# Routed experts of a gated attention and mixture-of-experts block: gate and up as three rounded products

**Profiler page.** How to read it: one execution, slowest core, us unless ns; L and a number is a source line. 1 busy time by engine, 2 the same in 40 slices (tenths; PEclk the granted TensorE clock), 3 DMA queues, 4 the chain that set the end, 5 groups by cost and what they waited for, 6 DMA issues and landing times.

```text
span 709.0 us, 12719 instructions
## 1 busy us (share of the span) xinstructions
PE 651.7 (92%) x4156; PEld 542.2 (76%) x4156; DVE 431.8 (61%) x1140; ACT 338.2 (48%) x1021; POOL 360.6 (51%) x315
## 2 busy tenths in 40 slices
PE   3997899999999998999899999999999999999920
PEld 1566678887887887778788888888888888888820
DVE  0933768888888888874464645455555555455406
ACT  1145567776777677443143433443444434344410
POOL 3640111566556655783035666656566566564750
PEclk9999999999999999999999999999999999999975
DMA  9999999412211221224559999999999999999759
GB/s 252 422 343 318 335 339 341 172 49 72 74 49 53 69 73 49 83 100 146 180 138 238 255 255 234 227 226 255 247 261 264 261 235 254 248 214 253 142 84 324
DMA packets 89786, 144.21 MB, mean 203 GB/s; under 512 B 8081, under 2 KB 63729, under 8 KB 89329
## 3 DMA queue, kind: packets, MB, share of 16 engines
q1 hardware_dynamic: 62352, 108.58, 48.4%
q0 software_dynamic: 23472, 30.65, 23.1%
q10 hardware_dynamic: 3888, 4.04, 1.7%
HBM read 78.58 MB, written 64.65 MB: 202 GB/s over the span
## 4 chain that ended last, share of the span: by engine, by line
PE 86%; DVE 4%; DMA 3%; issue 2%; ACT 2%; POOL 1%; SPq 0%; POOLq 0%; ACTq 0%
PE SC L890 25%; PE A L911 8%; PE A L910 8%; PE A L695 8%; PE bank L743 6%; PE SC L712 5%; PE A L731 4%; PE bank L811 4%; PE SC L718 3%; PE SC L833 3%; PE A L848 2%; PE bank L631 1%; PE bank L632 1%; DMA w_q<-wkcq 1%; PE bank L770 1%
## 5 line engine op out<-in xcount | busy, mean ns | idle before, releaser
L464 POOL DMA_INDIRECT y<-yo_all,home x131 | 201.9, 1542 | 157.1 <-ACT yo_all L599 65.7
L890 PE MATMUL SC<-xnT_all,w_o 128*128 128x256 f32 (+3 forms) x876 | 190.1, 369 | 0.0
L890 PEld LDWEIGHTS SC<-xnT_all,w_o 128*128 128x128 f32 (+1 forms) x876 | 150.8, 187 | 19.9 <-issue 0.3
L599 ACT ACTIVATE yo_all<-A,chosen 128x256 f32<-128x256 f32 x192 | 77.1, 472 | 88.3 <-PE A L911 88.3
L426 POOL DMA_INDIRECT xbuf<-xrow,slot_row x96 | 95.6, 996 | 27.3 <-issue 26.8
L1192 DVE TENSOR_TENSOR kvT_all<-xnT_all,SC 128x384 f32<-128x384 f32 x64 | 35.5, 555 | 121.0 <-PE SC L890 121.0
L528 ACT ACTIVATE probs<-SC,negmax 128x128 f32<-128x128 f32 x256 | 89.8, 417 | 8.2 <-DVE negmax L992 8.2
L1130 DVE COPY xnT_all<-bank 128x384 f32<-128x384 f32 x128 | 65.4, 553 | 30.3 <-PE bank L811 30.2
L910 PE MATMUL A<-w_o,kvT_all 128*128 128x256 f32 x274 | 81.6, 379 | 1.4 <-ACT yo_all L599 1.4
L911 PE MATMUL A<-t,qT 128*128 128x256 f32 x274 | 81.5, 379 | 0.0
L609 ACT ACTIVATE xnT_all<-SC 48x384 f32<-48x384 f32 x64 | 31.0, 484 | 79.7 <-PE SC L890 79.7
(11 more groups left out here) (149 smaller groups left out, 1020.5 us busy)
## 6 DMA issues: line engine op xcount, KB each, us to landing
w_o<-ew SPq DMA_DIRECT2D x64, 496.0 KB, 3.9
xbuf<-empty SPq DMA_DIRECT2D x4, 6576.0 KB, 53.0
fused<-xbuf SPq DMA_DIRECT2D x64, 411.0 KB, 6.2
y<-zrow SPq DMA_DIRECT2D x2, 2432.0 KB, 31.7
t<-ew SPq DMA_DIRECT2D x64, 48.0 KB, 4.9
y<-yo_all,home POOLq DMA_INDIRECT x131, 5.9
x_all<-x SPq DMA_DIRECT2D x4, 512.0 KB, 13.4
w_q<-wq SPq DMA_DIRECT2D x2, 1024.0 KB, 17.0
```

Source lines behind the costliest of these rows:

```text
L464: pool.indirect_dma_start(y2[e % 2], bass.IndirectOffsetOnAxis(ap=home[:, e % NS, j:j + 1], axis=0), yo[e % 4][:, j, :], None, compute_op= ...
L599: ins = act.activation(yo[e % 4][:, j, :], yps(j), ACT.Copy, scale=chosen[:, e % NS, 0, j:j + 1])
L890: mm = pe.matmul(ps[:, lo:hi], w[:, d, a:b], XT[e % 2][:, d, lo:hi], start=(d == 0), stop=(d == DCH - 1))
```

**Timings so far.**

| what | before |
|---|---|
| time, median of 3 runs | 709.72 us (709.62 to 710.04) |
| the profiled execution | 710.85 us, span 709.0 us, mean granted clock 0.979 |
| busy share of the span: PE, PEld, DVE, ACT, POOL | 92%, 76%, 61%, 48%, 51% |
| PE busy from 400 to 640 us, in the expert loop | 240.0 of 240.0 us |
| chain of waits that ended last, share of PE | 86% (line 890, gate and up: 25%) |

**Computes.**

```python
buf = jnp.zeros((E, C, D), x.dtype).at[se, pos_c].add(...)   # E = 64, C = 384, D = 256
g = jnp.einsum('ecd,efd->ecf', buf, w_gate)                  # F = 176
u = jnp.einsum('ecd,efd->ecf', buf, w_up)
eo = jnp.einsum('ecf,edf->ecd', jax.nn.silu(g) * u, w_down)
gathered = eo[se, pos_c] * (sw * valid.astype(sw.dtype))[:, None]
y = jnp.zeros_like(x).at[st].add(gathered).reshape(B, S, D)
return y + _shared_swiglu(hidden_states, sh_gate, sh_up, sh_down)
```

**Modification.** Rows and the gate and up weights of an expert are each split into a high part, rounded to the type float32r, and a low part, the rest. ScalarE makes the rows' high part from PSUM (two copies of 128 x 384), DVE the low part by a subtraction (in place of its two copies); GpSimd makes the weights' high part (one copy of 128 x 736) and DVE the low part (one subtraction of 128 x 736). Gate and up are then three products in place of one float32 product. GpSimd's copy for expert e + 3 stands ahead of its wait for landed results in step e. The parts have two buffers each, in place of the rows' two float32 buffers and in the memory of weights of the attention.

```diff
-        XT = [old[:, q * DCH * CAP:(q + 1) * DCH * CAP].rearrange("p (c n) -> p c n", c=DCH) for q in range(2)]
+        XT_parts = [[rounded(f"XT{q}_{part}", "xnT_all", [P, DCH, CAP], (2 * q + k) * DCH * CAP * 4) for k, part in enumerate(("high", "low"))]
+                    for q in range(2)]
+        WE_parts = [[rounded(f"WE{q}_{part}", "w_q", [P, DCH, GUW], (2 * q + k) * DCH * GUW * 4) for k, part in enumerate(("high", "low"))]
+                    for q in range(2)]
...
-        sG = old[:, at:at + CAP]
-        sC = old[0:F1, at + CAP:at + 2 * CAP]
+        sG = old[:, 2 * at:2 * at + CAP]
+        sC = old[0:F1, 2 * at + CAP:2 * at + 2 * CAP]
+        up_weights = lambda e: w_e[e % 4][:, 0:DCH * GUW].rearrange("p (c f) -> p c f", c=DCH)
...
+            def weights_high(e):
+                pool.wait_ge(we_loaded[e % 4], 32 * (e // 4 + 1))
+                wait(pool, gu_done, e - 1)
+                pool.tensor_copy(WE_parts[e % 2][0][:, :, :], up_weights(e)).then_inc(wehigh_ready, 1)
+
+            pool.wait_ge(sgu_done, 3 * N // SG)
+            for e in range(2):
+                weights_high(e)
             pool.wait_ge(homes_clear, 32)
             pool.wait_ge(counts_ready, 2)
             for first in range(0, E, AHEAD):
                 rows, landed = (load_values(pool, row, first, first + AHEAD) for row in (counts, y_count))
                 for e in range(first, first + AHEAD):
+                    if e == 0:
+                        weights_high(2)
+                    if e + 3 < E:
+                        weights_high(e + 3)
                     if e >= 2:
                         hold(pool, y_landed[e % 2], landed[e])
                         pool.sem_inc(y_through, 1)
...
+            def rows_high(e):
+                act.wait_ge(xt_done, e + 1)
+                wait(act, gu_done, e - 1)
+                for d in range(DCH):
+                    act.copy(XT_parts[e % 2][0][:, d, :], xt_ps[d]).then_inc(xthigh_ready, 1)
+
+            act.wait_ge(sd_done, 3)
+            rows_high(0)
+            act.wait_ge(sd_done, N // SG)
             for e in range(E + 1):
+                if e + 1 < E:
+                    rows_high(e + 1)
                 if e < E:
                     act.wait_ge(g_done, e + 1)
...
-                w = w_e[e % 4][:, 0:DCH * GUW].rearrange("p (c f) -> p c f", c=DCH)
                 pe.wait_ge(we_loaded[e % 4], 32 * (e // 4 + 1))
                 pe.wait_ge(xt_ready, 2 * e + 2)
+                pe.wait_ge(welow_ready, e + 1)
+                terms = [(d, k, x) for d in range(DCH) for k, x in PARTS]
 
                 def part(ps, a, b, lo, hi):
-                    for d in range(DCH):
-                        mm = pe.matmul(ps[:, lo:hi], w[:, d, a:b], XT[e % 2][:, d, lo:hi], start=(d == 0), stop=(d == DCH - 1))
+                    for t, (d, k, x) in enumerate(terms):
+                        mm = pe.matmul(ps[:, lo:hi], WE_parts[e % 2][k][:, d, a:b], XT_parts[e % 2][x][:, d, lo:hi], start=(t == 0), stop=(t == len(terms) - 1))
                     return mm
...
                 for d in range(DCH):
-                    dve.tensor_copy(XT[e % 2][:, d, :], xt_ps[d]).then_inc(xt_ready, 1)
+                    dve.wait_ge(xthigh_ready, 2 * e + d + 1)
+                    high, low = XT_parts[e % 2]
+                    dve.tensor_tensor(low[:, d, :], xt_ps[d], high[:, d, :].bitcast(F32), ALU.subtract).then_inc(xt_ready, 1)
+
+            def weights_low(e):
+                high, low = WE_parts[e % 2]
+                dve.wait_ge(wehigh_ready, e + 1)
+                dve.tensor_tensor(low[:, :, :], up_weights(e), high[:, :, :].bitcast(F32), ALU.subtract).then_inc(welow_ready, 1)
...
             for e in range(2):
                 select(e)
+            weights_low(0)
             shared_rows(3)
...
                 if e + 1 < E:
                     rows_leave(e + 1)
+                    weights_low(e + 1)
```

More of the change, by code:

```diff
@@ L260, in program @@
         padding_ready = sem("padding_ready")
+        wehigh_ready, welow_ready, xthigh_ready = sem("wehigh_ready"), sem("welow_ready"), sem("xthigh_ready")
         xt_done, xt_ready, gu_done, sg_ready, h_ready, dn_done, yo_ready = (
```

**Outcome.** New time over old: 1.0057, so slower.

The changed kernel takes 713.54 us (median of 5 runs, 713.12 to 715.97) against 710.04 us for the kernel before on the same chip: ratio 1.0057, 95% interval 1.0039 to 1.0076. It is about 4 us slower by that ratio.

What follows compares the result with a forecast made beforehand. The prediction took TensorE's work in the expert loop as the bound: 709.7 - 27 (wide products) + 23 (narrow products) + 8 (new stalls) = 714 us, range 692 to 727.

Steps and rivals of the forecast that it cites:

- TensorE bounds the kernel before in the loop: Expert loop: TensorE has no idle time, so its work there sets the end.
- the wide products: Gate and up at 256 columns: three rounded products cost 0.36 us against 0.43 us for one float32, saving 27 us.
- three narrow rounded products: Gate and up at 128 columns, nine experts: three rounded take 0.64 us against 0.21 us float32, giving back 23 us.
- GpSimd's copy takes 0.80 us: GpSimd's copy of 736 columns an expert: estimated at 0.80 us, between 0.61 and 1.36 us, 51 us in all.
- GpSimd's total work fits: GpSimd in the loop: 51 us of copies fit into 111 us of waits for ScalarE and landings.
- the chain of indirect DMAs, copy, subtraction, and gate and up: From GpSimd over DVE to TensorE: under 2 us of slack, exceeded by landing waits at times; 8 us of new stalls.
- The way to the other side: Narrow rounded products cost 0.06 us, nothing is given back, GpSimd keeps up: near 692 us, about one chance in four.

**Why the prediction came out right in its time, and where its terms were wrong.**

The main cause: over the experts with at most 256 rows, most of the loop, the changed kernel no longer runs at TensorE's pace but at GpSimd's. For one expert with two indirect DMAs GpSimd needs 5.05 us; without the copy it would be 3.7 us (an estimate, twice 1.54 + 0.30 us), and the copy adds 0.7 us. DVE's subtraction for the weights' low part adds 0.65 us more, as it starts when the copy ends and so runs when the next indirect DMA begins, which then takes 2.22 instead of 1.54 us. TensorE needed 4.76 us before and would now need 4.28 us, its step in the run without the copy. These two additions made to the kernel before, whose products stayed float32, took it from 710.44 to 718.31 us, with the same 5.05 us cycle. The copy alone left it at 709.11 us against 709.28 us. In the changed kernel, taking the copy away gave 694.75 us, cutting the subtraction to 8 columns gave 695.74 us, and moving the copy to ScalarE, with all parts of the change in place, gave 694.76 us.

- That TensorE bounds the kernel before in the loop: right. It was busy all the time from 400 to 640 us.
- That the wide products save 0.42 us an expert, 27 us in all, from 0.43 us for a float32 product and 0.12 us for a rounded one of 256 columns: right for the products, a little short for the expert. Six float32 products took 2.60 us and eighteen rounded ones 2.20 us, and TensorE's whole step fell by 0.48 us, about 31 us over 64 experts.
- That three narrow rounded products cost 0.64 us against 0.21 us, 23 us in all: wrong, and the largest miss of TensorE's part. No trace had such a product, and the guess that each costs as much as a whole float32 one was not taken from anything shown. They start 0.11 us apart; eighteen took 1.98 us against 1.33 us for six float32 ones. By TensorE's whole steps for the nine experts with more than 256 rows (6.08 us before, 6.18 us after), 5 us are given back. TensorE's work falls by 25 us, not by 4 us.
- That GpSimd's copy takes 0.80 us: right in size. Its shortest record is 0.80 us, and it adds 0.7 us to GpSimd's cycle. Records of 1.37 us overlap the DMA ahead of them and overstate it.
- That GpSimd's total work fits, as 51 us of copies stand against 111 us of waits for ScalarE and landings: only just. The stretched DMAs, which the sum lacks, took another 29 us, and 11 us of those waits are left.
- That the chain of indirect DMAs, copy, subtraction, and gate and up would put stalls on TensorE: right in place, but mis-sized. The forecast put 8 us; with 25 us saved and 4 us lost in the end it is about 29 us. The slack was counted with each instruction at its undisturbed length. What was left out is that the subtraction holds up GpSimd's next DMA: 43 DMAs longer by up to 0.7 us, on the engine that had just become the tight one. Up to 3 us of the 29 us come from TensorE's granted clock, which fell to 0.50 after two of the waits. Some 9 us remain in each of the three runs that relieve GpSimd.
- The two misses, 21 us too little saved on TensorE and 21 us too little for the stalls, cancel. That the forecast of 714 us met 713.5 us is luck, and so is its direction: with the narrow products at the 5 us that they give back, its own sum comes to 709.7 - 27 + 5 + 8 = 696 us, faster than before. Only the place of the stall was well founded. The way to the other side, a time near 692 us with nothing given back and few stalls, was real in kind but does not add up: 709.7 - 27 us is 683 us before any stall. It needs GpSimd to keep up, and the runs with the copy away or on ScalarE reached 695 us.

The collision could have been suspected from the operands. The Trainium skill, page "SBUF — State Buffer", section "Who interferes with whom", says that a DVE instruction with two inputs in SBUF contends with a GpSimd instruction that reads SBUF, and that whichever was issued first makes the other wait until it has ended. The trace agrees for a subtraction that is under way when an indirect DMA begins: the subtraction of 544.01 us, with both inputs in SBUF, ends 0.79 us after the DMA began, and the DMA is 0.68 us longer; the indirect DMA of 546.68 us began while DVE subtracted rows that come from PSUM (546.62 to 547.64 us) and took 1.54 us. For the other order it shows no wait: a subtraction that began during an indirect DMA kept its 0.92 us in 11 of 11 cases. The same section infers that a tensor_tensor, which the subtraction is, leaves the writing of DMA descriptors alone. An indirect DMA also reads its list of homes from SBUF, and which part of its work was held up is not shown.

What stays open: TensorE's work alone would give about 685 us (710 - 25), and the best variants stand at 695 us, with single executions from 687 to 700 us. In the trace without the copy, TensorE once waited 2.18 us for ScalarE, ScalarE 4.59 us for GpSimd's sign that earlier results had landed, and GpSimd 3.37 us for that landing. No run removed these waits, so what they cost in all is not shown.

**What to carry to other kernels.**

When work moves off the bounding engine, add up each helper's cycle for one step, its fixed gaps included, and compare it with the pace that the change aims at (4.3 us here), not with the old one (4.76 us): an engine that idles a third of the time can be the next bound. If an instruction on DVE reads two SBUF operands and is released by a GpSimd instruction, look at what GpSimd starts next, as the two run together. Here it helped to give the copy to ScalarE, one expert ahead of its use; at a place where the weights had not landed yet, the same move gained nothing (710.66 us). And price each shape that the traces don't show from both sides: half the columns saved nearly nothing here, and what holds a narrow product at 0.11 us no run shows.

**What the runs showed of the hardware.**

- A rounded product starts 0.12 us after its neighbour at 256 columns and 0.11 us at 128, with 128 output partitions; with 112 output partitions and 128 columns 0.10 us. A float32 product of the same shapes takes 0.43 and 0.22 us. Half the columns save nearly nothing in the rounded form.
- GpSimd's indirect DMA takes 1.54 us, and up to 2.29 us if a DVE subtraction of 128 x 736 from SBUF runs as it begins; one that begins before the subtraction stays at 1.54 to 1.61 us. In the five runs with whole subtractions, every indirect DMA of over 1.61 us ended 1.40 to 1.47 us after the end of the subtraction that it met. Six that began up to 0.04 us after the subtraction's start stayed at 1.54 us.
- A subtraction that begins during an indirect DMA is not lengthened (0.92 us). GpSimd's copy does hold DVE up: two small DVE instructions of 0.17 us took 1.93 us together beside it, and ended 0.03 us after it.
- After TensorE had stood idle for 2.07 and 2.25 us, its granted clock fell from 1.00 to 0.50 (from 2.4 to 1.2 GHz), and rounded products of 256 columns started 0.21 us apart in place of 0.12 us. After another wait of 2.07 us it did not fall.
